# First attention of a six-stage decoder: normalisation in block-transposed layout, scores in rings of three single PSUM banks

**Trace summary.** How to read it: one execution, slowest core, us unless ns; L and a number is a source line. 1 busy time by engine, 2 the same in 40 slices (tenths; PEclk the granted TensorE clock), 3 DMA queues, 4 the chain that set the end, 5 groups by cost and what they waited for, 6 DMA issues and landing times.

```text
span 1000.4 us, 14796 instructions
## 1 busy us (share of the span) xinstructions
PE 896.7 (90%) x5024; PEld 592.2 (59%) x5024; DVE 626.2 (63%) x1836; ACT 422.7 (42%) x1050; POOL 113.7 (11%) x177
## 2 busy tenths in 40 slices
PE   6888877769689999999999999998888888899996
PEld 4444444327336777777776868884555555685553
DVE  4699898867774444554454544225777777536775
ACT  2455555423642144434444443005666666504221
POOL 1000000002110470000000000113222222020011
PEclk9999999959789999999999999999999999999998
DMA  9400000000020010100010000002000000000000
GB/s 328 179 1 1 1 1 1 1 32 22 1 85 0 1 32 17 31 16 31 16 31 16 24 8 1 1 13 92 1 1 0 0 0 0 1 1 1 6 16 21
DMA packets 8492, 25.82 MB, mean 26 GB/s; under 512 B 1824, under 2 KB 4256, under 8 KB 7456
## 3 DMA queue, kind: packets, MB, share of 16 engines
q1 hardware_dynamic: 8448, 25.23, 7.2%
HBM read 24.18 MB, written 1.05 MB: 25 GB/s over the span
## 4 chain that ended last, share of the span: by engine, by line
PE 71%; DVE 22%; issue 4%; ACT 1%; DMA 1%; POOL 0%; SPq 0%; DVEq 0%; POOLq 0%; ACTq 0%
PE bank L912 11%; PE bank L1349 7%; PE bank L918 6%; PE bank L958 6%; DVE rope_t L659 5%; DVE rope_t L640 5%; PE bank L1125 3%; PE bank L488 3%; PE bank L1142 3%; PE bank L1149 3%; PE bank L860 3%; PE bank L950 3%; PE bank L1113 3%; PE bank L936 3%; PE bank L1133 2%
## 5 line engine op out<-in xcount | busy, mean ns | idle before, releaser
L912 PE MATMUL bank<-xT,wD 128*128 128x512 f32 x256 | 120.1, 593 | 1.1 <-ACT att L1001 1.1
L291 POOL TENSOR_SCALAR vareps<-mv 128x1 f32<-128x1 f32 x48 | 13.4, 279 | 738.8 <-DVE mv L273 650.0
L626 ACT ACTIVATE att<-bank 128x1024 f32<-128x1024 f32 x64 | 65.6, 1025 | 63.3 <-PE bank L488 63.3
L1061 DVE COPY big<-bank 128x256 f32 (+1 forms) x64 | 27.1, 424 | 103.5 <-PE bank L951 103.3
L1008 ACT ACTIVATE E<-E,nmax 128x128 f32<-128x128 f32 (+1 forms) x128 | 57.1, 447 | 77.4 <-DVE nmax L1044 77.4
L640 DVE TENSOR_REDUCE rope_t<-bank 128x4 f32<-128x1024 f32 x64 | 77.2, 1209 | 13.2 <-PE bank L480 13.2
L1349 PE MATMUL bank<-big,xT 128*128 128x512 f32 x160 | 72.6, 596 | 0.0
L488 PE MATMUL bank<-E,PT 32*128 32x256 f32 x352 | 55.5, 432 | 14.5 <-DVE rope_t L640 7.7
L300 ACT COPY xT<-bank 128x256 f32<-128x256 f32 x32 | 11.9, 372 | 130.0 <-PE bank L246 130.0
L912 PEld LDWEIGHTS bank<-xT,wD 128*128 128x128 f32 x256 | 46.2, 190 | 34.4 <-issue 31.6
L1125 PE MATMUL bank<-keys,att 128*128 128x256 f32 x256 | 66.0, 381 | 0.3 <-DVE nmax L1235 0.2
(11 more groups left out here) (219 smaller groups left out, 1902.4 us busy)
## 6 DMA issues: line engine op xcount, KB each, us to landing
wD<-in_wD SPq DMA_DIRECT2D x16, 384.0 KB, 3.0
big<-in_wF SPq DMA_DIRECT2D x1, 2560.0 KB, 8.6
big<-in_woE SPq DMA_DIRECT2D x1, 2048.0 KB, 18.2
woD<-in_woD SPq DMA_DIRECT2D x1, 2048.0 KB, 7.9
xT<-in_xT SPq DMA_DIRECT2D x1, 1024.0 KB, 4.8
keys<-in_wqk SPq DMA_DIRECT2D x1, 1024.0 KB, 6.8
woD<-in_ctxtok SPq DMA_DIRECT2D x2, 512.0 KB, 9.5
big<-in_ctxT SPq DMA_DIRECT2D x1, 1024.0 KB, 10.1
```

What stands on the lines that cost most here:

```text
L626: act.activation(et(r, kt)[:, pair * 1024:(pair + 1) * 1024], bank2[2][:, :], ACT.Exp).then_inc(S["a_ex"], 1)
L912: ins = pe.matmul(bk[:, :], wD[par][:, c % 2, k, :], xT[:, k, (c // 2) * 512:(c // 2) * 512 + 512], start=(k == 0), stop=(k == KD - 1))
```

**Old kernel.**

| what | value |
|---|---|
| median of three runs | 1005.67 us |
| profiled execution, its own time | 1002.96 us |
| span of that execution in the profile | 1000.4 us |
| mean granted TensorE clock, share of full | 0.967 |
| TensorE matmul busy, share of the span | 896.7 us, 90% |
| VectorE busy, share of the span | 626.2 us, 63% |
| ScalarE busy, share of the span | 422.7 us, 42% |
| VectorE busy from 50 to 200 us | 21.7 to 23.5 us in each 25 us |
| TensorE matmul busy from 50 to 200 us | 18.5 to 20.6 us in each 25 us |

**Computes.**

```python
q1 = _heads(x @ q1_w.T, B, S)   # k1, q2, k2, v in the same way
scale = jnp.sqrt(jnp.float32(HEAD_DIM))
attn1 = jax.nn.softmax(jnp.einsum('bhqd,bhkd->bhqk', q1, k1) / scale, axis=-1)
attn2 = jax.nn.softmax(jnp.einsum('bhqd,bhkd->bhqk', q2, k2) / scale, axis=-1)
lam = lambda_param.reshape(1, NUM_HEADS, 1, 1)
out = jnp.einsum('bhqk,bhkd->bhqd', attn1 - lam * attn2, v)
out = out.transpose(0, 2, 1, 3).reshape(B, S, D_MODEL)
return out @ o_w.T
```

**Modification.** For the normalisation of a round, the output bank's copy in SBUF (128 x 512) is transposed in blocks of 32 x 32 by VectorE, which puts a query on each partition and the 32 rows of a head along the columns. The sums then stand in one column of each of 16 blocks; the reciprocal works on 128 x 16, the product on 128 x 256 and the difference on 128 x 128; a second block transpose of 128 x 256 puts the result back, with 16 rows of zeros for each head in place of the second half. Before, the sums were spread with a shuffle and all operations ran on 512 columns, the difference on 256.

Scores with queries as rows now use a ring of the three banks 0 to 2 from step 4 on (steps 0 to 3 still use the pairs in banks 0 to 3), transposed scores a ring of the banks 3 to 5. The row maximum and the exponential, each one instruction on a pair of banks (1024 columns) before, become two on one bank each (512 columns), and semaphores count single banks.

```diff
         osb = rope_t[:, 0:512]
-        sbc = rope_t[:, 512:1024]
-        opr = rope_t[:, 1024:1536]
+        otr = rope_t[:, 512:1024].rearrange("p (c d) -> p c d", c=16)
+        opr = rope_t[:, 1024:1280].rearrange("p (c d) -> p c d", c=16)
+        odif = rope_t[:, 1280:1536].rearrange("p (c d) -> p c d", c=8)
         mpad = [[rope_t[:, 1536 + (2 * i + q) * P:1536 + (2 * i + q + 1) * P] for q in range(2)] for i in range(2)]
+        orec = sb("orec", [P, 16])
         spare = sb("spare", [P, 4])
...
+        def s_bank(n, jj):
+            return 2 * (n % 2) + jj if n < 4 else (2 * n + jj) % 3
+        def t_bank(t, jj):
+            return 3 + (2 * t + jj) % 3
...
                 rows = slice(32 * j, 32 * j + 32)
-                return pe.matmul(bank[2 * (n % 2) + jj][:, (1 - w) * SEQ:(2 - w) * SEQ], QM[r % 3][rows, w, qt * P:(qt + 1) * P],
+                return pe.matmul(bank[s_bank(n, jj)][:, (1 - w) * SEQ:(2 - w) * SEQ], QM[r % 3][rows, w, qt * P:(qt + 1) * P],
                                  KM[r % 3][rows, w, :], start=True, stop=True)
-            def shifted_mm(n, jj, w):
-                r, kt, pair = n // 4, n % 4 // 2, n % 2
+            def shifted_mm(t, jj, w):
+                r, kt, pair = t // 4, t % 4 // 2, t % 2
                 j = 2 * pair + jj
                 rows = slice(32 * j, 32 * j + 32)
-                return pe.matmul(bank[4 + jj][:, w * SEQ:(w + 1) * SEQ], KM[r % 3][rows, w, kt * P:(kt + 1) * P],
+                return pe.matmul(bank[t_bank(t, jj)][:, w * SEQ:(w + 1) * SEQ], KM[r % 3][rows, w, kt * P:(kt + 1) * P],
                                  QM[r % 3][rows, w, :], start=True, stop=True)
...
                 if n >= 2:
-                    pe.wait_ge(S["a_mx"], n - 1)
+                    pe.wait_ge(S["a_mx"], 2 * n - 2 if n < 4 else 2 * n - 1)
...
                 if n >= 1:
-                    pe.wait_ge(S["a_ex"], n)
+                    pe.wait_ge(S["a_ex"], 2 * n - 1)
...
-                pe.wait_ge(S["a_mx"], 4 * r + 4)
+                pe.wait_ge(S["a_mx"], 8 * r + 8)
                 pe.wait_ge(S["a_qk"], 2 * min(r + 2, ROUNDS))
...
                 b, g = r // NGRP, r % NGRP
-                pe.wait_ge(S["a_ex"], 4 * r + 2 * kt + 2)
+                pe.wait_ge(S["a_ex"], 8 * r + 4 * kt + 4)
                 if kt == 0 and r >= 1:
...
                             ins = score_mm(i, jj, w)
-                ins.then_inc(S["a_s"], 2)
+                ins.then_inc(S["a_s"], 4)
...
                     ins = score_mm(4, jj, w)
-            ins.then_inc(S["a_s"], 1)
+            ins.then_inc(S["a_s"], 2)
             pe.wait_ge(S["a_init"], 2)
...
                         last_t = shifted_mm(t, jj, w)
-                        if w == 1 and jj == 1:
+                        if w == 1:
                             last_t.then_inc(S["a_t"], 1)
                             last_s = score_mm(n, jj, w)
-                            if w == 1 and jj == 1:
+                            if w == 1:
                                 last_s.then_inc(S["a_s"], 1)
...
                 kt, pair = k // 2, k % 2
-                act.wait_ge(S["a_t"], t + 1)
                 if kt == 0 and r >= 1:
...
                     act.wait_ge(S["a_o"], 2 * r - 2)
-                act.activation(et(r, kt)[:, pair * 1024:(pair + 1) * 1024], bank2[2][:, :], ACT.Exp).then_inc(S["a_ex"], 1)
+                for jj in range(2):
+                    act.wait_ge(S["a_t"], 2 * t + jj + 1)
+                    act.activation(et(r, kt)[:, (2 * pair + jj) * 512:(2 * pair + jj + 1) * 512], bank[t_bank(t, jj)],
+                                   ACT.Exp).then_inc(S["a_ex"], 1)
                 if k == 0 and r + 2 < ROUNDS:
...
                 r, qt, pair = n // 4, n % 4 // 2, n % 2
-                dve.wait_ge(S["a_s"], n + 1)
-                dve.tensor_reduce(mpad[r % 2][qt].rearrange("p (i d) -> p i d", d=HD0)[:, 4 * pair:4 * pair + 4, 0],
-                                  bank2[n % 2][:, :].rearrange("p (i n) -> p i n", i=4),
-                                  AX.X, ALU.max, negate=True).then_inc(S["a_mx"], 1)
+                for jj in range(2):
+                    m = 2 * pair + jj
+                    dve.wait_ge(S["a_s"], 2 * n + jj + 1)
+                    dve.tensor_reduce(mpad[r % 2][qt].rearrange("p (i d) -> p i d", d=HD0)[:, 2 * m:2 * m + 2, 0],
+                                      bank[s_bank(n, jj)].rearrange("p (i n) -> p i n", i=2),
+                                      AX.X, ALU.max, negate=True).then_inc(S["a_mx"], 1)
...
                 dve.wait_ge(S["a_os"], r + 1)
-                dve.stream_shuffle(sbc, osb, [HD0 + i % HD0 for i in range(32)]).then_inc(c, 1)
-                dve.wait_ge(c, 3 * r + 1)
-                dve.reciprocal(sbc, sbc).then_inc(c, 1)
+                dve.transpose(rope_t[:, 512:1024], osb).then_inc(c, 1)
+                dve.wait_ge(c, 4 * r + 1)
+                dve.reciprocal(orec[:, :], otr[:, :, HD0]).then_inc(c, 1)
+                dve.wait_ge(c, 4 * r + 2)
+                dve.tensor_tensor(opr, otr[:, :, 0:HD0], orec[:, :].unsqueeze(2).broadcast_to([P, 16, HD0]),
+                                  ALU.mult).then_inc(c, 1)
...
                 b, g = r // NGRP, r % NGRP
-                dve.wait_ge(c, 3 * r + 2)
-                dve.tensor_tensor(opr, osb, sbc, ALU.mult).then_inc(c, 1)
-                dve.wait_ge(c, 3 * r + 3)
-                dve.scalar_tensor_tensor(oT[:, g * TOK + b * SEQ:g * TOK + (b + 1) * SEQ], opr[:, SEQ:512], neglam[:, g:g + 1],
-                                         opr[:, 0:SEQ], ALU.mult, ALU.add).then_inc(S["a_ot"], 1)
+                dve.wait_ge(c, 4 * r + 3)
+                dve.scalar_tensor_tensor(odif[:, :, 0:HD0], opr[:, 8:16, :], neglam[:, g:g + 1],
+                                         opr[:, 0:8, :], ALU.mult, ALU.add).then_inc(c, 1)
+                dve.wait_ge(c, 4 * r + 4)
+                dve.transpose(oT[:, g * TOK + b * SEQ:g * TOK + (b + 1) * SEQ], rope_t[:, 1280:1536]).then_inc(S["a_ot"], 1)
...
-            pool.memset(rope_t[:, 1536:2048], 0.0).then_inc(S["a_init"], 1)
+            pool.memset(rope_t[:, 1280:2048], 0.0).then_inc(S["a_init"], 1)
             pool.memset(VO[:, :, :, HD0:2 * HD0], 1.0).then_inc(S["a_init"], 1)
```

**Forecast.** VectorE was taken to set the first attention's rounds, TensorE after the change: 19 us gained in the rounds, 1 lost in the first two, 3 and 3 gained at the end, 24 to 25 us; forecast 981 us, 972 to 992.

**Effect.** New time over old: 0.9717, so faster.

The changed kernel takes 977.7 us (median of four runs, 974.75 to 978.62), the kernel before 1005.78 us in the same comparison (four runs): a ratio of 0.9717, with a 95% interval of 0.9692 to 0.9743, or 28 us less. The profiled execution took 974.75 us, its span is 972.7 us, against 1000.4 us before.

What follows compares the result with a forecast made beforehand.

Steps and rivals of the forecast that it cites:

- TensorE alone needs 9.43 us a round: First attention: augmentations without normalisation start 9.43 us apart, taken as TensorE's need; VectorE costs up to 1.87 us a round.
- The new normalisation costs about 2 us instead of 5.2: VectorE, each round: shuffle 0.73, reciprocal 3.35, product and difference, about 5.2 us, become two transposes and short operations, 2 us.
- The transposes had been priced by columns like the shuffle: VectorE, each normalisation: the two block transposes take about 0.73 and 0.4 us.
- Halving a maximum: VectorE, row maxima of 1.21 us split in two: perhaps 0.1 us more a pair, 0.4 us a round.
- The rings give back 0.45 us a round: TensorE after an augmentation waits for a half maximum of about 0.65 us, covered by later work; 0.45 us a round charged.
- 13.4 rounds gain 1.4 us, 19 us: Rounds of the first attention: from 11.3 to 9.9 us, 1.4 us gained in some 13.4 rounds, 19 us.
- The first rounds lose 1 us: First two rounds of the first attention: 1 us lost together.
- half banks hide 3 us of the exponentials: End of the attention: three exponentials of 1.03 us stood between products; half banks hide most, 3 us.
- the last normalisation is 3 us shorter: End of the attention: the last serial normalisation becomes 3 us shorter.

**Why the prediction came out right, and which terms were mis-sized.**

The forecast was 981 us, from 972 to 992; 977.7 us were measured. The main cause of the outcome is the reciprocal: cut from 512 to 16 columns a round in the old kernel, with nothing else changed (the division of the other columns is left out), it took the kernel from 1006.1 to 970.2 us. It took 3.35 us in each of 16 rounds on VectorE, which set the pace; at 0.25 us VectorE's work fits beside TensorE's.

Point by point:

- *TensorE alone needs 9.43 us a round, read from the early rounds without a normalisation.* Right: with the new normalisation alone, the 13 rounds from the third to the last augmentation took 9.43 us each. About 0.4 us of them are not TensorE's own work, but three short waits for the exponential of the step before (0.38 us in all).
- *The new normalisation costs about 2 us instead of 5.2.* Right: 2.17 us. The transposes had been priced by columns like the shuffle, 0.73 and 0.4 us, and took 0.70 and 0.45. Halving a maximum had been put at 0.1 us; two halves back to back took 1.29 us, a whole one 1.23. The section "3.8 The reshape front-end and per-opcode configuration" of the Trainium skill's page "Vector Engine (DVE) Microarchitecture Reference" says that the 32 x 32 transpose keeps up one element per cycle and lane. The trace fits a steady rate: 256 more columns took 258 ns more (703 - 445), 1.0 ns a column; how long a cycle is, no run here shows.
- *The rings give back 0.45 us a round, since TensorE must wait for the first half of the maximum just before.* Right in kind: that wait was 0.66 us after each augmentation, and it vanished when the halved maxima and exponentials went back to pairs of banks. What remains as the price of rings and halves is 9.83 - 9.43 = 0.40 us a round: 0.22 of it the halving (two exponentials of 512 columns take 1.09 us, one of 1024 takes 1.02, and TensorE waits for them three times a round) and 0.18 the rings. That is less than 0.66 because the ring of the transposed scores relieves TensorE elsewhere: it waited for exponentials 0.24 us a round with the rings and 0.61 us with halves on pairs. About 0.1 us between these figures is not accounted for.
- *13.4 rounds gain 1.4 us, 19 us.* Mis-sized: the 13 rounds gained 23.5 us. 19.1 us are shorter rounds, 1.47 us each, nearly the 1.4 of the forecast. The missing 4.3 us are TensorE's clock: before, it was granted at 0.50 in three places, and each cost 1.4 to 1.5 us; after, it was granted in full throughout. Before, TensorE kept stopping for row maxima (16.8 us from 60 to 160 us, 7.3 after); that the shorter stops kept the clock up fits this, but is not shown. The forecast took the typical round of 11.30 us for the mean, which was 11.63 us (151.21 / 13).
- *The first rounds lose 1 us.* Near in size, 1.5 us, but the forecast gave no working for it, so that is luck. One round took 12.05 us instead of 10.89, with a granted clock of 0.84 after and 0.91 before, from about the first to the third augmentation. It goes with the rings: with the rings and the old normalisation that round took 12.41 us, and in the four kernels with pairs of banks 10.80 to 10.89. How the rings lengthen it was not followed up.
- *At the end, half banks hide 3 us of the exponentials, and the last normalisation is 3 us shorter, 6 us.* The sum came close, 6.7 us, but by luck; its first term was mis-sized. The forecast counted three exponentials of 1.03 us between products; the trace of the kernel before has two behind the last augmentation, and half banks in the ring took each only to 0.61 us. The end took 24.07 us before, 17.37 after, and 18.15 with the new normalisation alone on pairs of banks: the rings are worth 0.8 us there. Of the 5.9 us that remain, 3.0 are the last normalisation with its copy (5.97 us before, 2.95 with the new one alone), as forecast. About 2.4 are TensorE's clock, which the forecast did not have: behind the last augmentation three groups of eight products took 1.56, 2.03 and 2.09 us before (granted clock 0.50 from 200 us on), and 0.99, 1.16 and 1.15 us after (1.00 until 181 us). The last 0.5 us are the last normalisation but one, which before outlasted TensorE's products.

So the net came within 4 us although the rounds were short by 4.5 us, the half banks at the end generous by 2.2, and 2.4 us of clock at the end stood in no term: the mechanism was right, the closeness of the sum is partly luck. The change as a whole is faster, but only by its first half: the new normalisation alone took 970.9 us (ratio 0.9638, 0.9619 to 0.9657), the whole change 977.7 us (ratio 0.9717, 0.9692 to 0.9743), and the rings with the old normalisation 1038.8 us. The forecast did not ask whether the rings were worth having at all; its own sum, 0.45 us lost in each of 13.4 rounds (6 us) against 3 us won at the end, said already that they were not.

The 1.0 us by which the five blocks behind the attention became longer says nothing on the change: from trace to trace of these six kernels they took 777.1 to 780.1 us, with their code unchanged. It was not tried to put the maxima in another order in the program of VectorE, which could shorten the wait of the three banks.

**What to carry to other kernels.**

Rounds in which a costly stage has not started yet, at the front of a pipelined loop, give the floor of the loop for nothing: here 9.43 us, which the rounds with the new normalisation then took. Choose such a round where the granted clock is full: the one before it took 10.89 us, in a stretch with a clock of 0.91. Here the shallower ring coupled two engines more tightly although its grains were finer: count how many steps the producer may run ahead of the consumer, and what stands between two consumer instructions in program order, before trading four banks for three. When two changes come as one, sum each by itself.

**What the hardware showed that was not expected.**

- A reciprocal on VectorE took 254 ns for 16 columns and 3353 ns for 512, which is 6.2 ns for each further column; a block transpose took 1.0 ns for each. The Trainium skill's page "VectorE: DVE Perf Modes", section "First, the fixed hardware budget", says that the reciprocal is an iterative division with a repeat count of 8. The trace agrees in that a further column costs more than one of a block transpose, 6.2 times as much; how that figure comes from the repeat count, no run here shows.
- The rings with the old normalisation made two losses of one: TensorE stopped for longer behind the reciprocal (no product at all from 100 to 102 us), the granted clock then stood at 0.50 from 103 to 106 us and at 0.80 over 100 to 125 us, and the first product after the stop took 0.76 us instead of 0.45. With the new normalisation, with rings or without, it was granted at 1.00 in the same stretch.
